# Second node layer of a graph network: stationary operands of neighbouring columns instead of every fourth column

## Chip, cores and metric

One core of one Trainium2 chip runs the whole program. The metric is device time in microseconds (us), from the runtime, median over several executions; the time before is 3042.85 us (three runs, 3042.05 to 3046.99). One further execution was taken under the hardware profiler; every row below is from that one.

## What is computed

A graph network layer with a residual, on 12500 nodes of 64 features and 212500 edges sorted by target node:

```
h   = relu(layernorm(x))
e   = silu(concat(h[row], h[col], dist) @ eW1 + eb1)
e   = silu(e @ eW2 + eb2)
agg = segment_sum(e, row)                       # 12500 x 128
out = silu(concat(h, agg) @ nW1 + nb1) @ nW2 + nb2
return x + out                                  # 12500 x 64
```

The change concerns the last line but one: the node layer, and in it the product with nW2 (128 x 64).

## The kernel before

The program has three stretches. Up to about 780 us it normalizes x, projects h, sorts the edges into records by blocks of 128 nodes and writes tables to HBM. Then a loop over 440 groups of edges follows (`NG`), each group of four tiles of 128 edges. The last 25 groups share their time with the node layer; this stretch, from group `TAIL` = 416 on, is written out in Python loops, one per engine (TensorE L1289, VectorE L973, ScalarE L1491), and each engine works through its list in that order, held only by semaphores.

For a group `g`:

- GpSimd (POOL) gathers the four tiles' source rows by an indirect DMA each (`gather`, L554) into the buffers `GA`. It may run up to four groups ahead of TensorE: it waits for the semaphore `z1` of group g-4.
- VectorE (DVE) builds one-hot tiles (`build`, L912), adds the distance term to the gathered rows (`weigh`, L920), and adds finished sums into `AGG` (`add`, L929). Every fourth group it also decodes records (`decode`, L892 to L900).
- TensorE (PE) transposes the one-hots (`mA`, L1205), multiplies the edge layers (`mB`, L1215 and L1217; `mC`, L1226 and L1228) and sums the messages by node (`mD`, L1237).
- ScalarE (ACT) copies the transposed one-hots (`tcopy`, L1434 and L1436) and applies the two edge SiLUs (`silu1`, L1442; `silu2`, L1448).

The node layer works on columns c = 0 to 24: blocks of 512 nodes, but the last one of 212. For each block:

- `load_u` and `load_nodes` (SP's queue) bring the precomputed part of h and the rows of x.
- `inner(c)`, L1275: TensorE multiplies nW1b with the aggregate of the block, into PSUM bank 1 (hidden units on partitions, 512 nodes side by side).
- `hidden(c)`, L956: VectorE adds the part of h into `UR`, an fp32 tile of 128 x 512.
- `silu3(c)`, L1489: ScalarE applies SiLU with the bias and writes `F1`, one of three fp32 tiles of 128 x 512.
- `outer(c)`, L1285: four matmuls whose stationary operand is a 128 x 128 piece of `F1` and whose moving operand is nW2 (128 x 64). Matmul j takes nodes j, j+4, j+8, ... of the block, so that partition n of bank 5 holds the four neighbouring nodes 4n to 4n+3 and a row of the output is 1 KB of neighbouring memory. It waits for `fo`, since bank 5 is one buffer.
- `finish(c)`, L971: VectorE adds bank 5 to the prepared rows of x (`biased`, L963), and `store` writes them out.

TensorE's order in the step of group g, with c = g - 415, is mA(g), mD(g-2), inner(c-3), mC(g-1), mB(g), outer(c-5). So outer(0) stands in the step of group 420, outer(19) in that of group 439, the last one with edges, and outer(20) to outer(24) follow in five shorter steps.

fp32 operands go through TensorE in two passes: each fp32 matmul of the program shows as two MATMUL and two LDWEIGHTS (weight load, PEld) instructions, so one outer is eight of each. Transposes (L1215) take one pass.

Of the kernel before, what the change touches and what calls it, by code (L numbers as in the profile page):

```python
# [4 lines left out]
N, NF, HF = 12500, 64, 128  # L5
# [44 lines left out]
def ge(eng, sem, val):  # L50

    if not isinstance(val, int) or val > 0:
        eng.wait_ge(sem, val)


def gnn(nc, x, src, dst, ew, eW1, eb1, eW2, eb2, nW1, nb1, nW2, nb2, out):
    fp32, bf16, i32, fp16 = mybir.dt.float32, mybir.dt.bfloat16, mybir.dt.int32, mybir.dt.float16
    ALU, ACT, AX = mybir.AluOpType, mybir.ActivationFunctionType, mybir.AxisListType
# [8 lines left out]
    with ExitStack() as ctx:  # L67
        def sb(name, shape, dt):
            return ctx.enter_context(nc.sbuf_tensor(name, shape, dt))

        def sem(name):
            return ctx.enter_context(nc.semaphore(name))
# [28 lines left out]
        nb1c = sb("nb1c", [HF, 1], fp32)  # L101
        nW1a = sb("nW1a", [NF, HF], fp32)
        nW1b = sb("nW1b", [HF, HF], fp32)
        nW2s = sb("nW2s", [HF, NF], fp32)
# [123 lines left out]
        UR = [OHS[:, 3072 + k * 1024:3072 + (k + 1) * 1024].bitcast(fp32) for k in range(3)] + [sb("UR", [P, 512], fp32)]  # L228
        F1 = [QSall[:, HF + k * 512:HF + (k + 1) * 512] for k in range(3)]
# [29 lines left out]
        banks = [ctx.enter_context(nc.psum_tensor(f"bk{i}", [P, 512], fp32)) for i in range(8)]  # L259
# [12 lines left out]
        s = {n: sem("s_" + n) for n in names}  # L272
# [84 lines left out]
        def size(c):  # L357

            return (512, P) if c < NFC else (4 * LASTF, LASTF)
# [632 lines left out]
        def _(e):  # L992
# [47 lines left out]
            for l in range(16):  # L1040
                last = e.matmul(banks[2][:, 0:NH], SPREAD[:, l, :], CNT[:, :, l], start=(l == 0), stop=(l == 15))
            last.then_inc(s["hc"], 1)
            e.wait_ge(s["x8"], 1)
            for k in range(2):
                last = e.transpose(XTb[:, k * P:(k + 1) * P], X8[:, k, :, :].rearrange("p c j -> p (c j)"), identb[:, :])
# [116 lines left out]
            for t in range(NR + OFF + 4):  # L1162
# [28 lines left out]
                if NSLOT < t <= NSLOT + 12 and (t - NSLOT - 1) % 3 == 0:  # L1191
# [4 lines left out]
                             start=True, stop=True).then_inc(s["mb"], 1)  # L1196
# [81 lines left out]
            def outer(c):  # L1278

                w, rows = size(c)  # L1280
                e.wait_ge(s["fd"], c + 1)
                ge(e, s["fo"], c)
                cols = F1[c % 3][:, 0:w].rearrange("p (n j) -> p j n", j=4)
                for j in range(4):
                    last = e.matmul(banks[5][0:rows, j * NF:(j + 1) * NF], cols[:, j, :], nW2s[:, :], start=True, stop=True)  # L1285
                last.then_inc(s["ft"], 1)

            e.wait_ge(s["uc"], NB)
            for g in range(TAIL, FINAL + NF2 + 5):  # L1289
                c = g - FINAL  # L1290
                if g < NG:
                    mA(g, g % 4)
                if g - 2 < NG:
                    mD(g - 2, (g - 2) % 4)
                if 0 <= c - 3 < NF2:
                    inner(c - 3)
                if g - 1 < NG:
                    mC(g - 1, (g - 1) % 4)
                if g < NG:
                    mB(g, g % 4)  # L1300
                if 0 <= c - 5 < NF2:
                    outer(c - 5)
# [3 lines left out]
        def _(e):  # L1306
# [177 lines left out]
            def silu3(c):  # L1484

                w, rows = size(c)
                e.wait_ge(s["fa"], c + 1)
                ge(e, s["ft"], c - 2)
                e.activation(F1[c % 3][:, 0:w], UR[c % 4][:, 0:w], ACT.Silu, bias=nb1c[:, :]).then_inc(s["fd"], 1)  # L1489

            for g in range(TAIL, FINAL + NF2 + 4):  # L1491
                c = g - FINAL
                if g < NG:
                    tcopy(g, g % 4)
                if g - 1 < NG:
                    silu2(g - 1, (g - 1) % 4)
                if g < NG:
                    silu1(g, g % 4)
                if 0 <= c - 4 < NF2:
                    silu3(c - 4)  # L1500
# [21 lines left out]
```

## Time and profile before

| | before |
|---|---|
| median of three runs | 3042.85 us |
| the profiled execution | 3045.74 us |
| its span, first to last instruction | 3043.9 us |
| PE, PEld busy in the span | 2631.1, 2095.8 us |
| DVE, ACT, POOL busy in the span | 2134.4, 1587.4, 2011.8 us |
| mean granted TensorE clock | 0.985 of 2.4 GHz |

Engines in the rows: PE is the matmul side of TensorE, PEld its weight loads, which overlap it; SP is the engine whose queue carries plain DMAs. A row of a group gives the line, engine and operation, output <- inputs, shapes and type, count, then busy time in us and the mean duration of one in ns, then the idle time ahead of it and what ended it. A duration of a matmul or load contains the way through the pipeline; the pace of a run of them is read from the start of the first to the end of the last. A timeline row gives start, length, engine, line, and in brackets the idle time ahead. A windows row gives the stretch, its length, busy time (and count) of PE, PEld, DVE, ACT and POOL, PEclk (the granted clock as a share of 2.4 GHz), the share of the DMA engines, GB/s.

### The profile page before, as it was taken

The page shows a single profiled execution, that of the slowest core. Times are in us where ns is not written, and L with a number is a line of the kernel's source. Part 1 is how long each engine was busy: PE and PEld are TensorE (multiplying, and loading weights), DVE is VectorE, ACT ScalarE, POOL GpSimd, SP SyncE. Part 2 cuts the span into 40 slices and gives each one's busy share as a digit, 9 for nine tenths or more (in the row PEclk, how much of TensorE's full clock was granted, in tenths as well). Part 3 has the DMA queues.
Part 4 walks back from the last instruction along what each step waited for, and adds up shares of the span by engine and source line. Part 5 has one row for each costly group of instructions (what it writes and reads, how often), then busy time and mean ns, then how long its engine had stood idle before and what let it go on. Part 6 is the DMA issues. An engine that isn't in the chain of part 4 may idle for free.

```text
span 3043.9 us, 77246 instructions
## 1 busy us (share of the span) xinstructions
PE 2631.1 (86%) x21453; PEld 2095.8 (69%) x21754; DVE 2134.4 (70%) x7362; ACT 1587.4 (52%) x3341; POOL 2011.8 (66%) x2075
## 2 busy tenths in 40 slices
PE   7899999988588888888888888888888888888899
PEld 4455555555477777777777777777777777777788
DVE  8999999997566666666666666666666666666675
ACT  3777777777344444444444444444444444444444
POOL 1254444455677777777777777777777777777772
PEclk7999999999799999999999999999999999999999
DMA  3011111111222222222222222222222222222343
GB/s 95 20 39 27 39 28 39 34 34 27 49 59 60 59 58 59 59 59 59 58 59 59 60 59 58 59 59 60 58 59 59 59 59 58 58 59 56 77 124 97
DMA packets 366550, 171.91 MB, mean 56 GB/s; under 512 B 289990, under 2 KB 330622, under 8 KB 366430
## 3 DMA queue, kind: packets, MB, share of 16 engines
q0 software_dynamic: 69600, 123.49, 16.6%
q1 hardware_dynamic: 274638, 36.43, 7.8%
q10 hardware_dynamic: 22192, 10.53, 1.2%
q8 instruction: 59, 0.97, 0.1%
q14 instruction: 61, 0.50, 0.1%
HBM read 139.24 MB, written 31.04 MB: 56 GB/s over the span
## 4 chain that ended last, share of the span: by engine, by line
POOL 52%; PE 20%; issue 19%; ACT 4%; DVE 3%; DMA 1%; another core or an unknown queue 0%; ACTq 0%; SPq 0%; DVEq 0%; POOLq 0%
POOL GA L554 52%; PE bk L1080 4%; PE bk L1114 2%; PE bk L1146 2%; PE bk L1068 2%; ACT BIG L1353 2%; PE bk L1285 2%; PE bk L1069 1%; PE bk L1108 1%; PE bk L1228 1%; PE bk L1237 1%; ACT SQ L1366 1%; ACT H L1374 1%; PE bk L1067 1%; DVE GA L745 1%
## 5 line engine op out<-in xcount | busy, mean ns | idle before, releaser
L554 POOL DMA_INDIRECT GA<-q_d,IX x1758 | 1671.2, 951 | 546.8 <-issue 533.0
L920 DVE SCALAR_TENSOR_TENSOR GA<-c_bc,EW,GA 128x128 f32<-128x128 f32 x1758 | 558.1, 348 | 429.7 <-DMA GA<-q_d,IX 426.3
L929 DVE TENSOR_TENSOR BIG<-bk,BIG 128x128 f32 x1758 | 513.2, 292 | 366.1 <-issue 158.0
L1215 PE MATMUL bk<-identf,GA 128*128 128x128 f32 x1758 | 501.2, 285 | 253.2 <-issue 234.6
L1217 PE MATMUL bk<-OHS,P 128*128 128x128 bf16 x5274 | 696.9, 225 | 0.1
L1442 ACT ACTIVATE ED<-bk,eb1c 128x512 f32<-128x512 f32 x440 | 302.1, 687 | 702.4 <-PE bk L1217 684.2
L1217 PEld LDWEIGHTS bk<-OHS,P 128*128 x5274 | 501.8, 96 | 111.0 <-issue 0.2
L1237 PE MATMUL bk<-ED 128*128 128x128 f32 x3516 | 504.2, 287 | 0.0
L519 POOL DMA_INDIRECT rec_d<-BIG,GA x208 | 246.7, 1186 | 375.5 <-issue 285.7
L1228 PEld LDWEIGHTS bk<-W,ED 128*128 128x128 f32 x3516 | 463.9, 192 | 24.2 <-issue 7.6
L1228 PE MATMUL bk<-W,ED 128*128 128x128 f32 x3516 | 465.2, 275 | 12.2 <-issue 0.9
L1215 PEld LDWEIGHTS bk<-identf,GA 128*128 128x128 f32 x1758 | 247.8, 141 | 320.1 <-issue 290.3
L1237 PEld LDWEIGHTS bk<-ED 128*128 128x128 f32 x3516 | 429.2, 192 | 12.3 <-issue 0.3
L1448 ACT ACTIVATE ED<-bk 128x512 f32<-128x512 f32 x440 | 261.7, 595 | 325.8 <-PE bk L1228 324.0
L1434 ACT ACTIVATE OHS<-bk 128x512 bf16<-128x512 bf16 x440 | 260.5, 592 | 178.7 <-issue 127.6
L912 DVE TENSOR_SCALAR OHS<-iob,LI 128x128 bf16<-128x128 bf16 x1758 | 332.3, 265 | 19.2 <-PE bk L1205 19.0
L1353 ACT ACTIVATE BIG<-bk 128x512 f16<-128x512 f32 x416 | 247.2, 594 | 63.6 <-PE bk L1114 47.5
L1436 ACT ACTIVATE ED<-OHS 128x512 f32<-128x512 bf16 x440 | 275.2, 626 | 0.0
L745 DVE TENSOR_REDUCE GA<-bk 128x4 f32<-128x396 f32 x416 | 235.8, 568 | 40.5 <-PE bk L1069 34.4
L1080 PE MATMUL bk<-BIG 128*128 128x256 f16 x1664 | 249.3, 272 | 0.0
L773 DVE TENSOR_TENSOR BIG<-BIG,P 128x2048 f16<-128x2048 f16 x188 | 228.8, 1217 | 0.0
L1205 PE MATMUL bk<-identb,OHS 128*128 128x128 bf16 x1758 | 171.3, 220 | 56.6 <-issue 36.9
(248 smaller groups left out, 2680.4 us busy)
## 6 DMA issues: line engine op xcount, KB each, us to landing
GA<-q_d,IX POOLq DMA_INDIRECT x1758
q_d<-QS SPq DMA_DIRECT2D x14, 448.0 KB, 3.2
u_d<-QS ACTq DMA_DIRECT2D x98, 64.0 KB
OHS<-u_d SPq DMA_DIRECT2D x18, 256.0 KB, 3.0
rec_d<-ED SPq DMA_DIRECT2D x16, 220.0 KB, 10.0
RW<-rec_d SPq DMA_DIRECT2D x110, 32.0 KB
rec_d<-BIG,GA POOLq DMA_INDIRECT x208, 2.4
HT<-hT_d ACTq DMA_DIRECT2D x99, 32.0 KB
```

What stands on the lines that cost most here:

```text
L554: e.indirect_dma_start(G[k % 4 * U + u], None, q_d, bass.IndirectOffsetOnAxis(ap=IX[g // BG % 2][:, k * U + u:k * U + u + 1], axis=0))\
L912: ins = e.tensor_scalar(OHb[k % 4][:, u, :], iob[:, :], li[:, w:w + 1], None, ALU.is_equal)
L920: ins = e.scalar_tensor_tensor(out=G[k % 4 * U + u], in0=c_bc[:, :], scalar=ew[:, w:w + 1], in1=G[k % 4 * U + u], op0=ALU.mult, op1=ALU.add)
L929: e.tensor_tensor(AGG[:, ds(v, P)], banks[6 + k % 2][:, u * P:(u + 1) * P], AGG[:, ds(v, P)], ALU.add).then_inc(s["ad"], 1)
L1080: last = e.matmul(PZ[q % 2], AO[v % 4][:, k, :], BV[v // 2 % 3][:, v % 2 * GC + k, :], start=(v % 8 == 0 and k == 0), stop=(v % 8 == 7 and ...
L1215: e.matmul(z, G[k * U + u], identf[:, :], is_transpose=True, start=True, stop=False)
L1217: last = e.matmul(z, P3[q][:, ds(v, HF)], OHT[k % 2][:, u * P:(u + 1) * P], start=False, stop=(q == 2))
L1228: last = e.matmul(z[:, u * HF:(u + 1) * HF], E1[k % 2][:, u * P:(u + 1) * P], W2[:, :], start=False, stop=(u == n - 1))
L1237: last = e.matmul(banks[6 + k % 2][:, u * P:(u + 1) * P], E2[k % 2][:, u * HF:(u + 1) * HF], OHf[k][:, u, :], start=True, stop=True)
L1353: e.activation(AO[v % 4].rearrange("p c a -> p (c a)"), banks[7][:, 0:GC * P], ACT.Relu).then_inc(s["a1"], 1)
L1436: e.activation(OHf[k][:, 0:tiles(g), :], OHb[k][:, 0:tiles(g), :], ACT.Copy).then_inc(s["of"], 1)
L1442: e.activation(E1[k % 2][:, 0:n], banks[2][:, 0:n], ACT.Silu, bias=eb1c[:, :]).then_inc(s["e1"], 1)
```

## The change

`outer` takes its four stationary operands as four runs of neighbouring columns of `F1`. So that these hold the same nodes as before, `silu3` writes `F1` in that order: the nodes j, j+4, j+8, ... of the block stand side by side. It writes neighbouring elements and reads `UR` by steps of four elements (16 bytes); before, it read and wrote neighbouring elements, and the weight loads of `outer` read `F1` by steps of four. No instruction is added, dropped or moved on any engine, all shapes and types stay, and no semaphore changes.

```diff
                 ge(e, s["fo"], c)
-                cols = F1[c % 3][:, 0:w].rearrange("p (n j) -> p j n", j=4)
                 for j in range(4):
-                    last = e.matmul(banks[5][0:rows, j * NF:(j + 1) * NF], cols[:, j, :], nW2s[:, :], start=True, stop=True)
+                    last = e.matmul(banks[5][0:rows, j * NF:(j + 1) * NF], F1[c % 3][:, j * rows:(j + 1) * rows], nW2s[:, :],
+                                    start=True, stop=True)
                 last.then_inc(s["ft"], 1)
...
                 ge(e, s["ft"], c - 2)
-                e.activation(F1[c % 3][:, 0:w], UR[c % 4][:, 0:w], ACT.Silu, bias=nb1c[:, :]).then_inc(s["fd"], 1)
+                e.activation(F1[c % 3][:, 0:w].rearrange("p (j n) -> p j n", j=4),
+                             UR[c % 4][:, 0:w].rearrange("p (n j) -> p j n", j=4), ACT.Silu, bias=nb1c[:, :]).then_inc(s["fd"], 1)
```

## Rows read from the trace of the kernel before

**Rows 1.** The page: costliest group of its table, POOL's gathers over the whole span.
```profile
L554 POOL DMA_INDIRECT GA<-q_d,IX x1758 | 1671.2, 951 | 546.8 <-issue 533.0
```

**Rows 2.** Chain in order of time, group 436's step: start us, length us, what.
```profile
2998.86 1.87 PE bk L1285 x8
...
3000.95 0.95 PE bk L1237 x8
...
3002.97 0.89 PE bk L1228 x8
...
3004.99 1.87 PE bk L1285 x8
```

**Rows 3.** Groups by form, from 2840 us to the end, of PEld.
```profile
L1285 PEld LDWEIGHTS bk<-nW2s,QS 128*128 128x128 f32 x192 | 46.7, 327 | 1.7 <-ACT QS L1489 0.8 <-issue 0.8
L1228 PEld LDWEIGHTS bk<-W,ED 128*128 128x128 f32 x260 | 34.1, 192 | 8.6 <-issue 7.6
L1285 PEld LDWEIGHTS bk<-nW2s,QS 128*53 128x53 f32 x8 | 0.9, 200 | 0.8 <-issue 0.8
```

**Rows 4.** PEld timeline and source of L1168 (one moving column); its window, PEclk 0.50.
```profile
52.69 0.50 PEld L1168 LDWEIGHTS bk<-GA,P 128*128 128x128 f32 x2 [1.37 <-DVEq L711]
L1168 PEld LDWEIGHTS bk<-GA,P x2: 287/310/333, 52.7 to 52.9; 128*128 128x128 f32 x2
45.00:60.00 15.00, 10.14 (x35) 4.52 (x33) 9.88 (x43) 3.81 (x16) 1.12 (x1) 0.50 0.01 2
```

**Rows 5.** Groups by form of ACT: the third SiLU, and a copy that reorders.
```profile
L1489 ACT ACTIVATE QS<-OHS,nb1c 128x512 f32<-128x512 f32 x18 | 12.8, 712 | 0.6 <-DVE OHS L956 0.6
L1328 ACT ACTIVATE LATE<-P 128x1664 bf16<-128x1664 bf16 x1 | 3.9, 3887 | 0.0
```

**Rows 6.** Timeline of ACT in the step of rows 2.
```profile
3000.98 0.60 ACT L1434 ACTIVATE OHS<-bk 128x512 bf16<-128x512 bf16 x1 [0.79 <-PE bk L1205]
...
3005.02 0.69 ACT L1442 ACTIVATE ED<-bk,eb1c 128x512 f32<-128x512 f32 x1 [0.53 <-PE bk L1217]
3005.61 0.71 ACT L1489 ACTIVATE QS<-OHS,nb1c 128x512 f32<-128x512 f32 x1
```

**Rows 7.** Timeline of DVE from that step's add to the next finish.
```profile
3002.42 1.56 DVE L929 TENSOR_TENSOR BIG<-bk,BIG 128x128 f32 x4 [1.17 <-PE bk L1237]
...
3005.48 1.13 DVE L920 SCALAR_TENSOR_TENSOR GA<-c_bc,EW,GA 128x128 f32<-128x128 f32 x4
3006.96 0.42 DVE L971 TENSOR_TENSOR H<-bk,H 128x256 f32<-128x256 f32 x1 [0.34 <-PE bk L1285]
```

**Rows 8.** Ten steps: window and POOL's group; timelines of POOL, PE and DVE.
```profile
2906.70:2967.90 61.20, 60.94 (x467) 54.75 (x471) 43.23 (x162) 30.11 (x50) 46.58 (x49) 1.00 0.48 137
L554 POOL DMA_INDIRECT GA<-q_d,IX x49 | 48.1, 981 | 14.9 <-issue 14.6 <-PE bk L1217 0.3
2901.03 0.94 POOL L554 DMA_INDIRECT GA<-q_d,IX  x1 [0.30 <-issue]
2905.61 0.27 PE L1215 MATMUL bk<-identf,GA 128*128 128x128 f32 x1
2899.85 0.35 DVE L920 SCALAR_TENSOR_TENSOR GA<-c_bc,EW,GA 128x128 f32<-128x128 f32 x1 [2.16 <-DMA GA<-q_d,IX]
3000.39 1.23 POOL L554 DMA_INDIRECT GA<-q_d,IX  x1 [0.30 <-issue]
```

**Rows 9.** The end: chain, DVE timeline, and windows with the clock (0.70).
```profile
3029.23 0.86 PE bk L1275 x2
...
3032.45 2.07 PE bk L1285 x8
...
3035.18 2.12 PE bk L1285 x8
3027.83 0.69 DVE L956 TENSOR_TENSOR OHS<-bk,OHS 128x512 f32<-128x512 f32 x1
3034.00:3038.00 4.00, 2.64 (x12) 2.38 (x11) 1.17 (x3) 0.00 (x0) 0.00 (x0) 0.70 0.10 33
```

## The prediction

> **What bounds the kernel now.** I read the page first. Its costliest group are GpSimd's gathers, which come every 951 + 546.8/1758 = 951 + 311 = 1.26 us, so four of them, one group, take 5.05 us [rows 1]. The loop over edges runs at that pace, and the change doesn't touch it. So I leave the page and read the last 140 us, in which the changed lines run: the chain in order of time, the groups by form, then the timeline of each engine through one step.
>
> The chain of the last stretch holds TensorE alone. One step, from outer to outer, goes from 2998.86 to 3004.99: 6.13 us, of which outer (L1285) takes 1.87 [rows 2]. The reader should see that no other engine stands in the list, and that eight loads and matmuls with a moving operand of only 64 columns take twice the 0.89 of L1228 and 0.95 of L1237, whose moving operands have 128 columns [rows 2]. Over ten such steps, 2906.7 to 2967.9, TensorE is busy 60.94 of 61.20 us, at full clock [rows 8]: there it is the bound in every step.
>
> **What one outer costs, and why.** Its pace is 1.87/8 = 234 ns per load and matmul. The weight load takes 327 ns against 192 for L1228, with the same 128 columns in fp32 [rows 3]. The last block's load of 53 columns takes 200 ns: 127 ns less for 75 columns fewer, 1.7 ns a column [rows 3]. So the load, not the matmul, sets the pace, and it grows with the columns at about 1.8 ns each (234/128). L1228 and L1237 load neighbouring columns at 0.89/8 = 111 to 0.95/8 = 119 ns a pair, and there the matmul of 128 columns may be the longer half. The row that has a contiguous fp32 load beside almost no matmul is L1168: two loads take 0.50 us, the first alone 0.287, so the second adds 0.213; the granted clock there is 0.50, 1.2 GHz [rows 4]. At 2.4 GHz, which the ten steps of [rows 8] have, that is 107 ns. I take 111, which is nearest in kind and lies between 107 and 119. **One full outer becomes 8 x 111 = 0.89 us and gives back 0.98.**
>
> What speaks against this is a rule of the Trainium skill, TensorE: Matmul & The Clock Gate, section LDWEIGHTS: the time of a load follows from its number of columns alone, about columns/1.2 ns, so 107 ns for 128. By that rule alone neighbouring columns would change nothing. Row L1285, with 234 ns a pair and 128 columns, disagrees with it; L1168 agrees.
>
> **What ScalarE pays.** silu3 now reads by steps of 16 bytes. It takes 712 ns for 512 columns [rows 5]; no row shows an fp32 read by such steps. Below: nothing lost, 0.71. Above: the one copy that reorders, L1328, takes 3887/1664 = 2.34 ns an element [rows 5], which for 512 would be about 1.2 us and a start-up of 0.3, so 1.5. I take 1.0, nearer to TensorE's own 1.8 ns a column than to nothing, and keep 0.71 to 1.5. A gain is excluded, since input and output were both contiguous. It costs nothing on the path: after silu3 ends, 3000.19, ScalarE waits 0.79 for TensorE's next transposes [rows 6], and its copy of them (0.60) is needed only when mB starts, at 3003.86, 2.9 us after them [rows 2]. A shorter outer brings these transposes 0.98 earlier, so that silu3 runs into that copy. But mB lasts 1.13 us (3003.86 to 3004.99), and from its end to the next mB now pass 6.13 - 1.13 - 0.98 = 4.0 us. silu3 begins 0.62 after mB's end (3005.61) [rows 6]; with it and 0.6 for the copy, the cover is gone when silu3 passes 2.8 us.
>
> The Trainium skill, Advanced Engine Details and Errata, section SBUF Cachelines, says that an access needs at least two hits on a line of 16 bytes, and that another line each time costs a penalty, whichever engine reads. By it the penalty leaves TensorE's loads and appears in silu3; rows of this kernel can't show the second half.
>
> **The loop's 20 outers.** outer(0) to outer(19): 20 x 0.98 = 19.5 us, if TensorE stays the bound at 6.13 - 0.98 = 5.15 a step. Who is late next?
> - **VectorE.** From the add, 3002.42, through bias, hidden, build and weigh (ends 3006.61) to the end of a finish (0.42) it works 4.6 us [rows 7]. Of its two waits, 0.34 and 1.17, the second contains 0.5 us from the end of mD, 3001.90 [rows 2], to the first add, in which the add's offsets are read; that stays. That is 5.1 us, just under TensorE's 5.15, and more in the three steps with a decode, five small instructions. Such a surplus is caught by a lead: weigh ends at 3006.61, and the mB that needs it starts one step after 3003.86, at 3009.99, 3.4 us later, or 2.4 with a shorter outer.
> - **GpSimd.** 49 gathers in 61.2 us, practically without a wait for others (0.3 us): 4 x 61.2/49 = 5.0 us a group, more where transfers collide [rows 8]. It starts close behind: counting back from the last gather (3000.39; group 439 has two, the others four), group 420's last ends at 2901.97 and its mB starts at 2905.61, 3.6 us later [rows 8]. Group 419 shows what can be needed: its last gather ended four gathers, 5.0 us, earlier, at 2896.97; VectorE sat 2.16 us for it and took the tile up at 2899.85 [rows 8]. That is 2.9 us, and 0.35 for weigh: 3.2. At a pace of 5.15 the distance grows slowly from 3.6 instead of reaching the 20 us of group 439 (its gathers end at 3001.62, its mB starts three steps after 3003.86, at 3022.2).
>
> Both neighbours are within 3% of the new pace, so I take off 1.0 us for steps in which one of them is late: **18.5 us**.
>
> **The end.** Four full outers (20 to 23) and the small one follow. They save 4 x 0.98 = 3.9, but the next thing is late: hidden(22) ends at 3028.52, and inner(23), which starts at 3029.23 in the chain, must wait for it [rows 9], so of the first 0.98 only 0.7 is gained, and the same hold on hidden(23) costs about as much again. I take off 0.8 for both. After that outer and finish alternate through the single bank: 2.73 us from 3032.45 to 3035.18 [rows 9], each round 0.98 shorter. The last block loads 53 columns, but the clock falls after 3034 (mean 0.70) [rows 9], and with TensorE idle more of the time it may fall as early; at 1.2 GHz its 64-column passes take as long as its loads now do. I give it nothing; at 2.4 GHz it would gain 0.4. **3.1 us.**
>
> **Sum.** 18.5 + 3.1 = 21.6 us, from the profiled execution's 3045.74: 3024.1. That execution lies 2.9 above the median of the runs shown, so against 3042.85 I predict 3021.3 us, 0.71% less. About 0.2%, 6.1 us, is what a measurement of this kernel can tell from no change.
>
> **The rivals.**
> 1. *A neighbour becomes the bound.* If VectorE's loop is 5.4 instead of 5.1, or a gather needs a lead of 4.5 us throughout, the loop's steps stop at 5.4: 20 x 0.73 = 14.6, with 3.1 behind it 17.7 us, so 3025. For it: the three paces of 5.0, 5.1 and 5.15. Against it: VectorE's waits in [rows 7] are almost all for TensorE, and lateness has about 2 us to be absorbed in. Chance 0.20.
> 2. *The contiguous load is faster than its rows show.* With moving operands of 64 columns a pass needs half of L1228's time; were the load no longer than that, an outer takes 0.5 us. TensorE would then wait for VectorE and GpSimd at 5.05 to 5.1, so the loop gives at most 20 to 21 us, the end 5: 26 us, 3017. Against it: L1168's 0.213 us at half clock. Chance 0.05.
> 3. *The change does not do what it says:* the 234 ns belong to small fp32 matmuls, not to the step between columns. Then nothing moves: 3043. Against it: 200 against 327 ns by columns alone, and L1168, with one column moving. Chance 0.02. The rule of the Trainium skill on loads, TensorE: Matmul & The Clock Gate, section LDWEIGHTS, would give this.
> 4. *Slower: silu3 takes the place of the load.* If a read by 16 bytes costs ScalarE so much that silu3 exceeds 2.8 us, the step is ScalarE's: 0.62 + silu3 + 0.6 + 1.13. It reaches the old 6.13 at silu3 = 3.8 us, (3.8 - 0.3)/512 = 6.8 ns an element; at 4.4 us a step is 6.75 and the loop loses 20 x 0.62 = 12 us, with the end some 14: 3057. For it: L1328 shows that reordering costs ScalarE something. Against it: that cost is 2.34 ns an element, and 6.8 is beyond any row. Chance 0.02.
>
> **How the numbers follow.** My forecast (TensorE stays the bound, gain 20 to 24) has 0.71. The forecast itself spans 3019 to 3024; the profiled execution and the highest of the runs lie 3 to 4 us above the median, which widens the upper side. Rival 1 reaches to 3027 and is taken in, rival 2 to 3016.5 too; outside are 3 and 4 and the far tail of 1. So the range is 3016.5 to 3028. Faster by over 0.2%: forecast, rivals 1 and 2, 0.95; within 0.2%: rival 3 and a silu3 between 3.5 and 4 us, 0.03; slower 0.02.
>
> **What would show it.** In the changed kernel's groups, L1285's load should fall from 327 to about 190 ns, its eight pairs in the chain from 1.87 to 0.85 to 0.95, the distance of outers from 6.13 to 5.1 to 5.3, silu3 rise from 712 to at most 1500. VectorE's wait for mD should nearly vanish, GpSimd's wait for L1217 in the last stretch too, and the last gathers should lead mB by 4 us, not 20. Wrong would be: L1285's pace unchanged (rival 3); steps of 5.4 with waits of L1215 for L920 or of L1275 for L956 (rival 1); ScalarE without idle time between L1489 and L1434, and L1217 or L1285 waiting for it (rival 4).

## The result and the profile after

| | before | changed |
|---|---|---|
| median | 3042.59 us (4 runs, 3042.05 to 3046.99) | 3023.2 us (4 runs, 3021.83 to 3024.22) |
| ratio, 95% interval | | 0.9933 [0.9916, 0.9950] |
| profiled execution, its span | 3045.74, 3043.9 us | 3023.31, 3021.5 us |

The change takes off 19.4 us of the median, 0.64%; 3021.3 us was predicted, within 3016.5 to 3028. In the changed kernel outer stands on L1284.

The groups by form, from 2840 us to the end, answer to [rows 3] and [rows 5]:

```profile
L1284 PEld LDWEIGHTS bk<-nW2s,QS 128*128 128x128 f32 x192 | 23.5, 192 | 1.6 <-issue 0.8 <-ACT QS L1489 0.8
L1284 PEld LDWEIGHTS bk<-nW2s,QS 128*53 128x53 f32 x8 | 0.9, 207 | 0.8 <-issue 0.8
L1489 ACT ACTIVATE QS<-OHS,nb1c 128x512 f32<-128x512 f32 x18 | 22.2, 1231 | 0.1
L1489 ACT ACTIVATE QS<-OHS,nb1c 128x212 f32<-128x212 f32 x1 | 0.7, 677 | 0.0
```

The full load falls from 327 to 192 ns, the very figure of L1228 before. The third SiLU rises from 712 to 1231. The last block's load of 53 columns keeps its duration; experiment e1 shows why.

The chain in order of time, one step, answers to [rows 2]:

```profile
2989.51 0.89 PE bk L1284 x8
...
2990.63 0.95 PE bk L1237 x8
...
2994.68 0.89 PE bk L1284 x8
```

Outer is 0.89 us instead of 1.87, and a step 5.17 instead of 6.13. All other pieces keep their lengths. TensorE is still the bound: in 57 us of these steps it is busy 56.69, at full clock.

```profile
2904.00:2961.00 57.00, 56.69 (x509) 49.48 (x514) 46.29 (x172) 37.57 (x55) 43.29 (x46) 1.00 0.53 150
```

The timeline of ScalarE in that step answers to [rows 6]:

```profile
2989.55 0.69 ACT L1442 ACTIVATE ED<-bk,eb1c 128x512 f32<-128x512 f32 x1 [0.53 <-PE bk L1217]
2990.14 1.24 ACT L1489 ACTIVATE QS<-OHS,nb1c 128x512 f32<-128x512 f32 x1
2991.27 0.59 ACT L1434 ACTIVATE OHS<-bk 128x512 bf16<-128x512 bf16 x1
```

The wait of 0.79 us ahead of L1434 is gone: the longer SiLU runs straight into the copy, and nothing waits for it.

The waits from 2904 to 3003 us (engine and line that waited, for whom, total us, times, longest):

```profile
DVE GA L920 <- DMA GA<-q_d,IX: 5.9, 8, 2.3
DVE BIG L929 <- PE bk L1237: 4.6, 6, 1.1
...
POOL GA L554 <- PE bk L1217: 0.3, 1, 0.3
```

In the same stretch before, 2905.5 to 3022 us, these two waits were:

```profile
DVE BIG L929 <- PE bk L1237: 22.5, 18, 1.5
...
POOL GA L554 <- PE bk L1217: 6.6, 6, 1.4
```

Both neighbours have lost most of their slack, and VectorE now waits for gathers instead. Two of the 18 steps between outer(0) and outer(18) show it: 5.86 and 5.96 us instead of 5.16. The first, by the timeline:

```profile
2924.42 0.35 DVE L920 SCALAR_TENSOR_TENSOR GA<-c_bc,EW,GA 128x128 f32<-128x128 f32 x1 [0.74 <-DMA GA<-q_d,IX]
2924.87 0.30 PE L1215 MATMUL bk<-identf,GA 128*128 128x128 f32 x1
2925.09 0.48 PE L1217 MATMUL bk<-OHS,P 128*128 128x128 bf16 x3
2920.02 0.33 PE L1217 MATMUL bk<-OHS,P 128*128 128x128 bf16 x3
```

A gather is late, weigh ends at 2924.77, and mB can start only at 2924.87, 0.1 us later than in an even step. The rest of the 0.7 lies inside mB: from its first matmul to outer it takes 1.74 us, one step earlier 1.13, and its groups of three L1217 take 0.42 to 0.48 us, one step earlier 0.33 (last row). Each L1217 matmul has an address from a register, and TensorE's sequencer, which reads its instructions ahead of the engine, runs a register instruction for each, 12 in an mB, about 0.12 us apart. One step earlier the first of the 12 ran 0.72 us ahead of mB's first matmul, while earlier matmuls were still running. In the late step the sequencer stood waiting for weigh, and the first ran 0.12 us behind that matmul. The 19 steps from group 420 on, in the traces of before, after, e1 and e4 to e7, agree: where the register work leads by 0.6 us or more, mB takes 1.12 to 1.13 us; where it leads by 0.2 to 0.6, up to 1.42; with less, 1.53 to 1.81. That the register work is the cause is read from this; no run takes it out.

The end, by the chain, answers to [rows 9]:

```profile
3008.49 0.70 DVE OHS L956
3009.32 1.10 PE bk L1275 x2
...
3011.93 1.09 PE bk L1284 x8
3013.12 0.44 DVE H L971
3013.69 1.19 PE bk L1284 x8
```

A round of outer and finish is 1.76 us (3011.93 to 3013.69) instead of 2.73, and inner(23) waits for hidden(22), which before ended 0.7 us ahead of it.

### The profile page after: what moved, and what is told of

The parts are those of the page before. It is cut to its first block, busy times and chain, and to the rows that moved or that the text cites. A ratio compares the mean times of both kernels' runs of the same rounds, so it can differ in the third digit from the quotient of the medians.

```text
span 3021.5 us, 77246 instructions
## 1 busy us (share of the span) xinstructions
PE 2610.5 (86%) x21453; PEld 2072.7 (69%) x21754; DVE 2130.9 (71%) x7362; ACT 1597.9 (53%) x3341; POOL 2011.8 (67%) x2075
## 4 chain that ended last, share of the span: by engine, by line
PE 78%; issue 12%; ACT 4%; DVE 4%; POOL 1%; DMA 1%; another core or an unknown queue 0%; ACTq 0%; DVEq 0%; SPq 0%; POOLq 0%
PE bk L1217 15%; PE bk L1237 14%; PE bk L1228 14%; PE bk L1215 9%; PE bk L1205 5%; PE bk L1080 4%; PE bk L1114 2%; PE bk L1146 2%; PE bk L1068 2%; PE bk L1226 2%; ACT BIG L1353 2%; PE bk L1248 1%; PE bk L1069 1%; PE bk L1108 1%; POOL GA L554 1%
## 5 line engine op out<-in xcount | busy, mean ns | idle before, releaser
L1217 PE MATMUL bk<-OHS,P 128*128 128x128 bf16 x5274 | 698.8, 225 | 0.1
L1217 PEld LDWEIGHTS bk<-OHS,P 128*128 x5274 | 502.8, 96 | 111.9 <-issue 0.4
L1228 PEld LDWEIGHTS bk<-W,ED 128*128 128x128 f32 x3516 | 463.3, 192 | 23.8 <-issue 7.6
L1228 PE MATMUL bk<-W,ED 128*128 128x128 f32 x3516 | 464.4, 276 | 11.7 <-issue 0.4
L1434 ACT ACTIVATE OHS<-bk 128x512 bf16<-128x512 bf16 x440 | 260.4, 592 | 164.4 <-issue 126.8
```

The source lines that it names most:

```text
L1217: last = e.matmul(z, P3[q][:, ds(v, HF)], OHT[k % 2][:, u * P:(u + 1) * P], start=False, stop=(q == 2))
L1228: last = e.matmul(z[:, u * HF:(u + 1) * HF], E1[k % 2][:, u * P:(u + 1) * P], W2[:, :], start=False, stop=(u == n - 1))
```

## Experiments

The cuts of code show what differs from the changed kernel; `...` marks lines left out.

**e1: the loads' half of the change alone.**

```diff
-                e.activation(F1[c % 3][:, 0:w].rearrange("p (j n) -> p j n", j=4),
-                             UR[c % 4][:, 0:w].rearrange("p (n j) -> p j n", j=4), ACT.Silu, bias=nb1c[:, :]).then_inc(s["fd"], 1)
+                e.activation(F1[c % 3][:, 0:w], UR[c % 4][:, 0:w], ACT.Silu, bias=nb1c[:, :]).then_inc(s["fd"], 1)
```

> The weight loads of the second node layer take neighbouring columns, the third SiLU reads and writes neighbouring elements as before the change; so each row of the output holds another node's values (the nodes of a block change places). Theory, the gain is the loads' alone and the SiLU's cost is hidden: 8 loads and matmuls in 0.89 us as in the changed kernel, SiLU back at 0.71 us, steps of 5.16 us, time as the changed kernel's 3023 (3020 to 3026). Rival, the SiLU's 0.52 us more are on the path in the loop: steps of 4.7 to 5.0 us and 3012 to 3018.

Measured: 3021.45 us, ratio to before 0.9918 [0.9902, 0.9935], the changed kernel's within its interval. The groups by form:

```profile
L1284 PEld LDWEIGHTS bk<-nW2s,QS 128*128 128x128 f32 x192 | 23.4, 192 | 1.7 <-ACT QS L1489 1.1 <-issue 0.5
L1489 ACT ACTIVATE QS<-OHS,nb1c 128x512 f32<-128x512 f32 x18 | 12.8, 712 | 0.6 <-DVE OHS L956 0.6
L1284 PEld LDWEIGHTS bk<-nW2s,QS 128*53 128x53 f32 x8 | 0.6, 141 | 0.8 <-issue 0.8
```

The loads give the whole gain, even steps are 5.16 us, and the SiLU's 0.52 us are worth nothing on the path. Three of the 18 steps are late here too (5.45, 5.81 and 5.45 us), with the SiLU at 712 ns, so the late steps don't come from the longer SiLU. The last block's load depends on the clock. Here the granted clock fell from 1.00 to 0.50 (1.2 GHz) at 3015.0 us, in the midst of the last outer, TensorE having been busy for 1.32 of the 2 us before; the load is 141 ns in the mean, and that outer takes 0.8 us. In the changed kernel's profile the clock fell at 3014.5, a microsecond before the last outer, TensorE having been busy for 0.82 of the 1.5 us before; load and outer take 207 ns and 1.1 us.

**e2: the SiLU's half alone.** silu3 as in the change; the loads step by four columns again.

```diff
+                cols = F1[c % 3][:, 0:w].rearrange("p (n j) -> p j n", j=4)
                 for j in range(4):
-                    last = e.matmul(banks[5][0:rows, j * NF:(j + 1) * NF], F1[c % 3][:, j * rows:(j + 1) * rows], nW2s[:, :],
-                                    start=True, stop=True)
+                    last = e.matmul(banks[5][0:rows, j * NF:(j + 1) * NF], cols[:, j, :], nW2s[:, :], start=True, stop=True)
```

> The third SiLU reads by steps of 16 bytes as in the changed kernel, the weight loads read by steps of four columns as before; each row of the output holds another node's values. Theory: loads at 234 ns each and outer at 1.87 us, SiLU at 1.23 us, steps of 6.13 us, time as before, 3042.6 (3040 to 3046). Rival, the SiLU's cost is on the path: 0.5 us more in each of 25 blocks, 3050 to 3056.

Measured: 3045.68 us, ratio to before 0.9998 [0.9988, 1.0008], steps of 6.13 us. Groups by form:

```profile
L1285 PEld LDWEIGHTS bk<-nW2s,QS 128*128 128x128 f32 x192 | 46.7, 327 | 1.8 <-issue 1.6
L1489 ACT ACTIVATE QS<-OHS,nb1c 128x512 f32<-128x512 f32 x18 | 22.0, 1222 | 0.1
```

So ScalarE's cost comes with its own read, whatever the loads do, and costs no time.

**e3: two elements from each 16 bytes on both sides.** silu3 reads pairs, the loads take every second column; the two steps together give the same order of nodes.

```diff
-                e.activation(F1[c % 3][:, 0:w].rearrange("p (j n) -> p j n", j=4),
-                             UR[c % 4][:, 0:w].rearrange("p (n j) -> p j n", j=4), ACT.Silu, bias=nb1c[:, :]).then_inc(s["fd"], 1)
+                e.activation(F1[c % 3][:, 0:w].rearrange("p (a n b) -> p a n b", a=2, b=2),
+                             UR[c % 4][:, 0:w].rearrange("p (n a b) -> p a n b", a=2, b=2), ACT.Silu, bias=nb1c[:, :]).then_inc(s["fd"], 1)
...
+                cols = F1[c % 3][:, 0:w].rearrange("p (a n b) -> p a b n", a=2, b=2)
...
+                    last = e.matmul(banks[5][0:rows, j * NF:(j + 1) * NF], cols[:, j // 2, j % 2, :], nW2s[:, :], start=True, stop=True)
```

> The reordering is split: the SiLU reads pairs of neighbouring elements and steps from pair to pair by 16 bytes, the loads take every second column (8 bytes). Theory A, two elements in each 16 bytes are enough for both engines: loads at 111 ns, outer 0.89 us, SiLU at 0.71 us instead of 1.23, time as the changed kernel's, 3023 (3020 to 3026). Theory B, the cost grows with the step: loads at about 150 to 170 ns, outer 1.2 to 1.4 us, SiLU at 0.9 to 1.0, steps of 5.5 to 5.6 us, 3030 to 3034.

Measured: 3023.16 us, ratio 0.9928 [0.9911, 0.9944]. Groups by form, then the chain:

```profile
L1285 PEld LDWEIGHTS bk<-nW2s,QS 128*128 128x128 f32 x192 | 24.6, 197 | 1.7 <-ACT QS L1489 1.2 <-issue 0.5
L1489 ACT ACTIVATE QS<-OHS,nb1c 128x512 f32<-128x512 f32 x18 | 13.7, 761 | 0.6 <-DVE OHS L956 0.6
```

```profile
2943.32 0.94 PE bk L1285 x8
2948.53 0.94 PE bk L1285 x8
```

Theory A holds, with a small remainder: 0.94/8 = 118 ns a load and matmul instead of 111, SiLU 761 instead of 712. Both engines lose 6 to 7% instead of the 110 and 73% that a step of four costs them. The time can't be told from the changed kernel's.

**e4: what bounds the step next.** Two of the four matmuls (`for j in range(2)`).

> Only two of the four matmuls of the second node layer are issued in each block, so half of the output lacks them. It asks what bounds the step next. TensorE alone would need 5.16 - 0.45 = 4.71 us. Theory, GpSimd's gathers and VectorE stand at 5.0 to 5.1: steps of 5.0 to 5.2, with VectorE's wait for gathers and TensorE's for VectorE, the loop gains 2 us at most and the end 1 to 2, 3019 to 3022. Rival, TensorE alone sets the pace: steps of 4.7, 20 x 0.45 = 9 us in the loop, 3012.

Measured: 3018.47 us, half a microsecond below the forecast, ratio 0.9915 [0.9899, 0.9932]. Outer takes 0.45 us, and 18 steps from outer(0), 2904.59, to outer(18), 2995.63, are 5.06 us in the mean: 0.18 less than the changed kernel's 94.39/18 = 5.24, where 0.45 were taken out. The profiles of e1, e5 and e8, in which TensorE has the changed kernel's work, have 5.23, 5.18 and 5.25, so the gain a step is 0.13 to 0.19. But the theory's even steps of 5.0 to 5.2 are wrong: ten are TensorE's 4.71 to 4.73, and three are 6.0 to 6.5. In one of those, by the timeline:

```profile
2974.32 0.35 DVE L920 SCALAR_TENSOR_TENSOR GA<-c_bc,EW,GA 128x128 f32<-128x128 f32 x1 [1.44 <-DMA GA<-q_d,IX]
...
2974.77 0.30 PE L1215 MATMUL bk<-identf,GA 128*128 128x128 f32 x1 [0.55 <-issue]
...
2974.91 0.46 PE L1217 MATMUL bk<-OHS,P 128*128 128x128 bf16 x3
```

TensorE catches up with the gathers, waits for one once, then has some distance again. Four gathers follow each other in 5.06 us in the mean there (from 2895 us on), so their pace decides the mean of the steps, but not each step.

**e5: the SiLU reads in order and writes by steps.** Both views of silu3 end in `"... -> p n j"`: it goes through the block in the order of its input.

> The third SiLU goes through the block in the order of its input: it reads neighbouring elements and writes each 512 bytes behind the last, so that the first layer's tile is as in the changed kernel; the loads take neighbouring columns. Theory A, ScalarE pays for steps on the write side as on the read side: SiLU at 1.2 us. Theory B, writes by steps are free: 0.71 us. Either way it is hidden: steps of 5.16 us, outer 0.89, time as the changed kernel's within 3 us.

Measured, one run: 3025.01 us, steps of 5.16. The group:

```profile
L1489 ACT ACTIVATE QS<-OHS,nb1c 128x512 f32<-128x512 f32 x18 | 21.6, 1200 | 0.1
```

Theory A: writing each 512 bytes behind the last costs ScalarE as much (1200 ns) as reading by 16 bytes (1231).

**e6 and e7: how much cover silu3 has.** One (e6) or two (e7) more SiLUs of each block, into tiles that nobody reads:

```diff
+                ge(e, s["fd"], c)
+                for t in SPARE:
+                    e.activation(t[:, 0:w].rearrange("p (j n) -> p j n", j=4),
+                                 UR[c % 4][:, 0:w].rearrange("p (n j) -> p j n", j=4), ACT.Silu, bias=nb1c[:, :])
```

> The third SiLU of each block runs twice, the first time into a spare tile that nobody reads: 2 x 1.23 - 0.1 = 2.4 us a block. Theory, ScalarE has cover up to 2.8 us: steps stay at 5.16 us, ScalarE's idle time in the step is used up, time 3023 (3020 to 3027). Rival, the cover ended already at about 1.3 us: 1.1 us more in each step, 3045.

> The third SiLU of each block runs three times, twice into spare tiles that nobody reads: 3.5 us a block. Theory, the cover of 2.8 us is passed by 0.7: the step is ScalarE's, 0.62 + 3.5 + 0.6 + 1.13 = 5.85 us, the loop is longer by 20 x 0.7 = 14 us, 3037 (3034 to 3042), and TensorE waits for ScalarE's copy of the transposes. Rival, the cover is wider (over 3.5 us): 3023 to 3027.

Measured: e6 3026.69 us, ratio 0.9936 [0.9920, 0.9951], which can't be told from the changed kernel's; the 18 steps take 95.03 us, 0.6 more than in the changed kernel. ScalarE's timeline of one step in e6 (lines of code behind `SPARE` are one higher):

```profile
2969.53 1.23 ACT L1492 ACTIVATE SPARE<-OHS,nb1c 128x512 f32<-128x512 f32 x1
2970.67 1.21 ACT L1494 ACTIVATE QS<-OHS,nb1c 128x512 f32<-128x512 f32 x1
2971.77 0.58 ACT L1435 ACTIVATE OHS<-bk 128x512 bf16<-128x512 bf16 x1
```

The steps of e6 differ from the changed kernel's: 17 of the 18 take 5.20 to 5.41 us, where the changed kernel has even ones of 5.16 and two late ones. The copy L1435 now ends only 0.4 to 0.6 us ahead of mB's first matmul (1.5 and more in the changed kernel), TensorE's sequencer waits for it, and mB takes 1.15 to 1.38 us in all of these steps but one. So 2.4 us is already a little past what the step covers for nothing. At the end, where the last SiLUs follow each other, a round is 2.4 to 2.7 us instead of 1.75.

e7 3053.63 us, ratio 1.0024 [1.0015, 1.0034]: the two extra SiLUs turn the gain into a loss. The chain of e7:

```profile
2957.82 1.21 ACT SPARE L1492
2959.03 1.12 ACT QS L1494
2960.15 0.50 ACT OHS L1435
2960.65 0.04 issue
2960.69 0.33 PE bk L1216
2961.02 0.24 PE bk L1218 x3
...
2964.13 1.21 ACT SPARE L1492
```

The step is ScalarE's, as the theory has it, but 6.31 us long (2957.82 to 2964.13) and not 5.85: mB, which now waits in every step, runs for 1.7 us (2960.69 to the issue at 2962.41) instead of 1.13, with 0.24 and more for three L1218 where before the change they took 0.17. It is the same lengthening as in the two late steps above.

**e8: two banks for outer.** `fo` is waited for one block later, and outer and finish use `banks[(5, 3)[c % 2]]`.

> The changed kernel, with the second node layer writing into two PSUM banks in turn (5 and 3, of which the second is free in this stretch), so that a block's matmuls wait for the add of the block two before. Theory: in the loop nothing moves (5.16 us a step), at the end outer no longer waits for finish: the last three rounds of 1.7 us become 0.9 to 1.0 each, 1.5 to 2.0 us less than the changed kernel, 3021.5. Rival, the end is held by the chain of inner, hidden and SiLU: within 0.5 us of the changed kernel.

Measured: 3024.38 us, ratio 0.9931 [0.9917, 0.9944], which can't be told from the changed kernel. The trace shows the expected gain at the end: outer(22) to outer(24) run in one go,

```profile
3014.61 0.60 PE bk L1275 x2
3015.21 2.33 PE bk L1284 x24
```

and from the start of outer(18) to the end of the last finish pass 15.06 us instead of 17.47. Not all of these 2.4 us are the banks': in the changed kernel's profile the granted clock had fallen to 0.50 ahead of the last outer, here it stayed at 1.00. In e5, with one bank and full clock to the end of the last outer, the same stretch takes 16.92, so the second bank is worth 1.9, within the 1.5 to 2.0 expected. That is less than 0.1% and lies below what the times show. No version with the whole output tried here beats the changed kernel by its time.

**e9 and e10: steps of three and five elements.** Read of silu3 and loads both step by 3 (e9, below) or 5 (e10); a load has n = 128 columns in e9 and 102 in e10:

```diff
+                cols = F1[c % 3][:, 0:3 * n].rearrange("p (n j) -> p j n", j=3)
...
+                    last = e.matmul(banks[5][0:n, j * NF:(j + 1) * NF], cols[:, j % 3, :], nW2s[:, :], start=True, stop=True)
```

> SiLU read and weight loads both step by three elements (12 bytes); each block uses 384 of its 512 columns, and the fourth matmul repeats the first, so the output is not the reference's. Lines of 16 bytes: steps of 1, 2, 4 elements touch 32, 64, 128 lines for 128 columns, and 234 ns at 128 lines is 1.83 ns a line. Theory: 96 lines, 176 ns a load and matmul, outer 1.41 us; SiLU 384 x 1.37 + 285 = 812 ns. Rival, any step but 1 and 2 costs the full 234 ns: outer 1.87, SiLU 384 x 1.83 + 285 = 988 ns.

> SiLU read and weight loads both step by five elements (20 bytes); each block uses 510 of its 512 columns, a stationary operand has 102 columns, and four of the five column sets are used, so the output is not the reference's. Theory, a new line of 16 bytes costs 1.83 ns however far it is: 102 x 1.83 = 187 ns a load and matmul, outer 1.49 us; SiLU 510 x 1.83 + 285 = 1.22 us, as at four elements. Rival, the cost is proportional to the step: 102 x 2.29 = 234 ns, outer 1.87 us, SiLU 1.45 us.

Measured in one run each: 3035.49 and 3034.67 us (before 3047.4). In e9 outer is 1.39 us in the chain, 174 ns a pair; in e10 1.41 us, 176 ns for 102 columns. Chain and SiLU, e9 then e10:

```profile
2941.73 1.39 PE bk L1286 x8
...
L1491 ACT ACTIVATE QS<-OHS,nb1c 128x384 f32<-128x384 f32 x18 | 14.7, 814 | 0.5 <-DVE OHS L956 0.5
```

```profile
2940.55 1.41 PE bk L1286 x8
...
L1491 ACT ACTIVATE QS<-OHS,nb1c 128x510 f32<-128x510 f32 x18 | 22.1, 1226 | 0.1
```

Both theories of 16-byte lines hold (176 and 187 ns, 812 and 1220 expected; the load of e10 is 6% below), and both rivals fall. With the other kernels:

| step in elements | lines of 16 bytes per 128 columns | load and matmul, ns | SiLU, ns an element |
|---|---|---|---|
| 1 | 32 | 111 | 0.80 |
| 2 (SiLU: pairs) | 64 | 118 | 0.91 |
| 3 | 96 | 174 | 1.35 |
| 4 | 128 | 234 | 1.85 |
| 5 (102 columns) | 102 for 102 columns | 176 | 1.83 |

The SiLU's ns an element come from the full and the last block of the same kernel, as (1231 - 677)/(512 - 212) = 1.85.

## Why the prediction was right

- **The load's price.** Forecast 111 ns and 0.89 us an outer, measured 0.89. That the step between columns was the cause, and not the small matmul, is shown by e1 to e3, e9 and e10. The rule of the Trainium skill, TensorE: Matmul & The Clock Gate, section LDWEIGHTS, that the number of columns alone sets the time, fits here roughly for steps of one and two elements (111 and 118 ns, against its 107) and not from three on (174, 234). L1168, which the prediction counts for it, shows 213 ns at half clock; only scaled to full clock does that row give 107.
- **silu3's price.** I took 1.0 us between 0.71 and 1.5; 1.23 was measured. The guess of TensorE's 1.8 ns an element was the better neighbour than the middle: 512 x 1.85 + 285 is the measured value (285 ns is what the last block's 677 leaves beside 212 x 1.85). At 1.23 it costs nothing, as forecast (e1 against the changed kernel, e2 against before). The cover itself was put too wide. I had it that the copy is needed only when mB starts, which gave 2.8 us; but mB keeps its 1.13 us only where its register work runs some 0.6 us ahead, and the sequencer doesn't begin that before the copy is done (in e7 0.05 us behind the copy's end in each step). That leaves 2.2 us by estimate (2.8 - 0.6), and e6, at 2.4, has longer steps already. The Trainium skill, Advanced Engine Details and Errata, section SBUF Cachelines, asks for two hits on a line of 16 bytes; e3 agrees for both engines but for 6 to 7%.
- **The loop.** From the start of mB of group 420 to outer(20) it took 121.14 us before and takes 103.32: 17.8 us less, where 18.5 were forecast, 19.5 less 1.0 for late neighbours. Without late steps, at 5.16 each, it would be 19.3. The late steps exist and cost 1.5 us; what was undersized is the term for them. A step in which the gather comes late costs not the lateness of 0.1 us but 0.7 us, since mB then gets longer as well: the lead of 3.2 us that a gather was said to need lacks the 0.6 by which the register work has to run ahead. The cause of the lateness, gathers that VectorE waits for, was named. How many such steps there are is partly chance: in the profiles of e1, e5 and e8 they cost 1.3, 0.4 and 1.5 us.
- **The end.** From outer(20) to the last finish: 12.81 before, 9.73 now, 3.1 less, as forecast. The split was less exact: inner(23)'s wait alone cuts the first round's gain to 0.33 us (from outer(20) to outer(21) 3.17 before, 2.84 now), where 0.7 was forecast, and the second round loses only 0.1. The last block indeed gains nothing in this profile, its clock being down.
- **Together** the profiled executions differ by 20.9 us from mB of group 420 on, against 21.6 forecast; the changed one happens to reach that point 1.5 us earlier, ahead of all that was changed. The medians differ by 19.4, 2.2 less than forecast: 0.7 of that is the loop's, and the 1.5 between profiles and medians is far below what the interval resolves.
- **Rivals.** Rival 1 is half true: the gathers stand right behind TensorE, as e4 shows (0.18 us a step for 0.45 taken out), but they cost two steps, not all. Rival 2 falls: the contiguous load is at 111 ns and needs what L1228's does. Rival 3 falls with e1. Rival 4's mechanism is real, and its point was set too high: it put the loss at a silu3 of 3.8 us or more, but e7 was slower than before at about 3.5, with mB at 1.7 us in place of the 1.13 of its sum. At 1.23 the change is far from it.

## What to carry to other kernels

When a reordering has to be paid by someone, give it to the engine whose idle time in that very step covers it. Read that cover from the timeline of the step, and take it as an upper bound: here it gave 2.8 us, and at 2.4 the steps were already a little longer, since what waits for the result had work of its own to do ahead. Read the pace of a weight load from a run of pairs, and compare it with another load of the same type and columns in the same trace. A bound engine that is relieved of 16% of its step has its neighbours right behind it here, so the next 0.45 us taken out of it brought only 0.13 to 0.19.

## What the runs showed of the hardware beyond what was expected

TensorE's weight load and ScalarE's activation pay the same price for the same thing: about 1.7 to 1.85 ns for each line of 16 bytes, as soon as that is longer than their own pace (111 ns for 128 fp32 columns, 0.80 ns an element). The step of two fits as well: 118 ns for 64 lines, 0.91 ns an element at two to a line. Beyond one line an element the distance doesn't matter (176 ns for 102 columns at 20 bytes; 1200 ns for writes 512 bytes apart). And mB, a group of matmuls with register addresses, is longer by 0.4 to 0.7 us when it has to wait for its input (1.53 to 1.81 instead of 1.13), so that a wait costs TensorE more than its length. That goes with how far the register instructions run ahead, in seven traces; that they are the cause was not tried apart.
